# A message-passing kernel on one core: ten groups of source rows gathered from x and projected in place, with the projection stage written out

## What was changed

The first ten groups of four tiles (all seven of chunk 0 and three of chunk 1) gather rows of x instead of the table. These rows are projected where they lie, as ten more groups of the projection stage, after its 25; GpSimd waits for the table's saves only after them. Their sources are loaded, placed and made into indices ahead of the rest. The stage is written out without loops, with the preparation of chunks 0 and 1 and chunk 0's hidden layers between its groups, the latter in other PSUM banks. A partition now loads and saves four neighbouring rows (2 KB) rather than four rows of 512 B, in a ring of 8 slots instead of 4. The diff, cut to its core:

```diff
-RING = 4
+RING = 8
+SLOTS = NODE_GROUPS + 1
+RAW = 10
...
+        def raw(at, g):
+
+            return at in (0, 1) and at * GROUPS + g < RAW
...
+        def hidden_bank(at, n):
+
+            return (win_ps, upd_ps)[n % 2] if at == 0 else hid_ps[n % 2]
...
-            def save_group(g, ring):
+            def save_group(g):
 
                 sp.wait_ge(proj_copied, g + 1)
-                where = table[bass.ds(g * NG * P, NG * P), :].rearrange("(t p) f -> p t f", p=P)
-                sp.dma_start(where, proj[:, ring, :].rearrange("p (t f) -> p t f", f=P))\
-                  .then_inc(proj_saved[ring], 16)
+                row, ring = g * NG * P, g % RING
+                if g < NODE_GROUPS:
+                    sp.dma_start(table[row:row + NG * P, :].rearrange("(p t) f -> p (t f)", t=NG), proj[:, ring, :])\
+                      .then_inc(proj_saved[ring], 16)
...
+            sp.wait_ge(src_cleared, 1)
+            for p0, t0, n in sub_rows(0):
+                sp.dma_start(src_row[0][p0:p0 + n, :], src2[t0:t0 + n, :]).then_inc(src_loaded, 16)
...
+            def table_saved():
+
+                for ring in range(RING):
+                    pool.wait_ge(proj_saved[ring], 16 * (NODE_GROUPS // RING) + (32 if ring == 0 else 0))
...
             def chunk(k, b, at, norms):
                 c = 2 * k + b
                 pool.wait_ge(idx_ready, c + 1)
                 for g in range(groups_of(at)):
-                    if from_chunk(at, 2) and g in (0, 4):
-                        pool.wait_ge(msg_ready, GROUPS * (c - 2) + min(g + 4, GROUPS))
+                    if from_chunk(at, 2) and (g in (0, 4) or at == 2):
+                        pool.wait_ge(msg_ready, GROUPS * (c - 2) + (g + 1 if at == 2 else min(g + 4, GROUPS)))
 
 
                         pool.sem_inc(rows_free, 1)
+                    if at == 0 and g == 3:
+                        first_layer()
+                    if at == 1 and raw(at, g - 1) and not raw(at, g):
+                        table_saved()
+                    nodes = x if raw(at, g) else table
                     for v in tiles_of(at, g):
-                        pool.indirect_dma_start(rows[b][g][:, v - g * GT, :], None, table[:, :],
+                        pool.indirect_dma_start(rows[b][g][:, v - g * GT, :], None, nodes[:, :],
                                                 bass.IndirectOffsetOnAxis(ap=idx[b][:, v:v + 1], axis=0))\
                             .then_inc(gathered[b][g], 16)
...
+            def transpose_nodes(g):
+
+                if g < SLOTS:
+                    ring = g % RING
+                    pe.wait_ge(x_loaded[ring], 16 * (g // RING + 1) + (16 if g == NODE_GROUPS else 0))
+                    nodes = x_ring[:, ring, :, :]
+                else:
+                    b, i = divmod(g - SLOTS, GROUPS)
+                    pe.wait_ge(gathered[b][i], 16 * GT)
+                    nodes = rows[b][i][:, :, :]
+                if g >= 2:
                     pe.wait_ge(xT_copied, g - 1)
+                for i, n in enumerate(short(g)):
+                    last = nc.tensor.transpose(hid_ps[g % 2][:, i * P:i * P + n], nodes[0:n, i, :], ident[0:n, 0:n])
                 last.then_inc(xT_ready, 1)
 
...
+            def place_sources():
+
+                pe.wait_ge(const_pool, 7)
+                pe.wait_ge(src_cast, 1)
+                nc.tensor.matmul(row_ps[:, 0:V], src_f[:, :], row_select[:, :], start=True, stop=True)\
+                  .then_inc(src_placed, 1)
...
+            for g in range(SLOTS + RAW):
+                if g == 1:
+                    place_sources()
+                if g == 4:
+                    repeat_first_layer()
+                if g == 5:
+                    transpose_rows(0, 0, 0)
+                if g == 14:
+                    transpose_rows(0, 1, 1)
+                transpose_nodes(g)
+                if g == 1:
+                    pe.wait_ge(const_step, WUP)
+                if g >= 1:
+                    project_nodes(g - 1)
+                if g == 14:
+                    pe.wait_ge(const_pool, 12)
+                    pe.wait_ge(const_loaded, 16 * CONST_DMAS)
+                if 14 <= g < 22:
+                    hidden(0, 0, 0, (g - 14) // 4, (g - 14) % 4)
+            project_nodes(SLOTS + RAW - 1)
+            pe.wait_ge(xT_copied, SLOTS + RAW)
+            pe.wait_ge(proj_copied, SLOTS + RAW)
+            pe.wait_ge(const_step, CONST_STEPS)
+            pe.wait_ge(hid_copied, 8)
             for g in range(2):
                 edge_weights(0, 0, 0, g)
...
+            def load_x(g):
+
+                row, ring = g * NG * P, g % RING
+                if g >= RING:
+                    act.wait_ge(xT_ready, g - RING + 1)
+                if g < NODE_GROUPS:
+                    act.dma_start(x_ring[:, ring, :, :].rearrange("p t f -> p (t f)"),
+                                  x[row:row + NG * P, :].rearrange("(p t) f -> p (t f)", t=NG))\
+                       .then_inc(x_loaded[ring], 16)
...
+                if g >= SLOTS:
+                    b, i = divmod(g - SLOTS, GROUPS)
+                    nc.scalar.activation(rows[b][i][:, :, :].rearrange("p v f -> p (v f)"), w_ps[half][:, :],
+                                         ACT.Copy).then_inc(proj_copied, 1)
+                    return
...
+            for g in range(SLOTS + RAW):
+                copy_projected(g)
+                if g + RING < SLOTS:
+                    load_x(g + RING)
+                if g == 8:
+                    act.wait_ge(const_step, WUP)
+                    edge_squares(0)
+                    gaussians(0)
+                if g == 10:
+                    edge_norms(0)
+                if 14 <= g < 22:
+                    act.wait_ge(const_loaded, 16 * CONST_DMAS)
+                    silu(0, 0, g - 14, 0)
+                if g == 23:
+                    edge_squares(1)
+                    gaussians(1)
+                if g == 25:
+                    edge_norms(1)
             act.wait_ge(const_step, CONST_STEPS)
...
+            for g in range(SLOTS + RAW):
+                copy_xT(g)
+                if g == 1:
                     dve.wait_ge(wup_loaded, 64)
                     assert step(nc.vector.tensor_scalar(wup[:, :], wup_raw[:, :], 1.0 / math.sqrt(MUL), None,
                                                         ALU.mult)) == WUP
+                    settle()
+                if g == 4:
+                    edge_rows(0, 0, 0)
+                    repeat_w0()
+                if g == 7:
+                    edge_clips(0, 0, 0)
+                    edge_spans(0, 0, 0)
+                if g == 9:
+                    edge_sums(0, 0, 0)
+                if g == 11:
+                    edge_embedding(0, 0, 0)
+                    edge_units(0, 0, 0)
+                if g == 12:
+                    edge_one_hots(0, 0, 0)
+                    edge_rows(0, 1, 1)
+                if g == 16:
+                    edge_indices(0, 1, 1)
+                if g == 20:
+                    split_b2()
+                if g == 21:
+                    scale_wout()
+                if g == 22:
+                    edge_clips(0, 1, 1)
+                    edge_spans(0, 1, 1)
+                if g == 24:
+                    edge_sums(0, 1, 1)
+                if g == 27:
+                    edge_embedding(0, 1, 1)
             settle()
...
-                dve.wait_ge(gathered[b][g], 16 * GT * k + 16 * len(tiles_of(at, g)))
+                if raw(at, g):
+                    dve.wait_ge(proj_copied, SLOTS + GROUPS * at + g + 1)
+                else:
+                    dve.wait_ge(gathered[b][g], 16 * GT * k + 16 * len(tiles_of(at, g)))
                 dve.wait_ge(unit_ready, c + 1)
```

More of the change, by code:

```diff
@@ L45 @@
 assert GT == 4 and -(-LAST_TILES // GT) == 5 and 0 <= LAST_A - LAST_B <= 1 and LAST_A < T and CHUNKS % 2 == 0 and NODE_GROUPS % RING == 0 and LAG % 2 == 0
+assert RING % 2 == 0 and GROUPS < RAW < 2 * GROUPS and NG == GT
 def spread(ap, axis, n):
@@ L202, in build @@
         const_loaded = sem("const_loaded")
+        last_loaded = sem("last_loaded")
         const_pool = sem("const_pool")
@@ L215, in build @@
         rows_loaded = [sem(f"rows_loaded{b}") for b in range(2)]
+        src_cleared = sem("src_cleared")
+        src_loaded = sem("src_loaded")
+        src_cast = sem("src_cast")
+        src_placed = sem("src_placed")
         rows_ready = sem("rows_ready")
@@ L346, in load_rows @@
                     first = c * V + t0
-                    sp.dma_start(src_row[b][p0:p0 + n, :], src2[bass.ds(first, n), :]).then_inc(done, 16)
+                    if at != 0:
+                        sp.dma_start(src_row[b][p0:p0 + n, :], src2[bass.ds(first, n), :]).then_inc(done, 16)
                     sp.dma_start(dst_row[b][p0:p0 + n, :], dst2[bass.ds(first, n), :]).then_inc(done, 16)
@@ L370, in const @@
                 sp.dma_start(dst_ap, src_ap).then_inc(signal, 16)
-            def save_group(g, ring):
+            def save_group(g):
```

(263 more changed lines are left out.)

## The computation

```python
def reference(x, src, dst, edge_vec, edge_length, W_up0, W_up1, mlp_w0..2, mlp_b0..2, W_out0, W_out1):
    # x (12500, 128) f32; src, dst (400000,) int32, sorted by dst; E = 400000, MUL = 32
    Y1  = sqrt(3) * edge_vec / (norm(edge_vec) + 1e-12)
    emb = radial_embedding(edge_length)                  # (E, 8): gaussians of the clipped length
    h   = silu(emb @ mlp_w0 + mlp_b0)                    # (E, 64)
    h   = silu(h @ mlp_w1 + mlp_b1)
    w   = (h @ mlp_w2 + mlp_b2).reshape(-1, 4, 32)
    xs  = x[:, :32] @ W_up0 / sqrt(32)
    xv  = einsum('nmc,mk->nkc', x[:, 32:].reshape(-1, 32, 3), W_up1) / sqrt(32)
    ss, vv = xs[src], xv[src]                            # one row of 128 for every edge
    m0 = w[:, 0] * ss
    m1 = w[:, 1][:, :, None] * ss[:, :, None] * Y1[:, None, :]
    m2 = w[:, 2][:, :, None] * vv
    m3 = w[:, 3] * einsum('emc,ec->em', vv, Y1) / sqrt(3)
    msg_s = segment_sum(concat([m0, m3], 1), dst)
    msg_v = segment_sum(concat([m1, m2], 1), dst)
    out_s = msg_s @ W_out0 / sqrt(64)
    out_v = einsum('nmc,mk->nkc', msg_v, W_out1) / sqrt(64)
    return layernorm(x + concat([out_s, out_v.reshape(-1, 96)], 1) / 16)
```

## Where the time went without the edit

| | us |
|---|---|
| median of 3 runs | 3984.49 (3983.49 to 3984.84) |
| the profiled execution, its own time | 3978.5 |
| span in the profile | 3976.7 |
| GpSimd (POOL) busy | 2954.9 (74%) |
| TensorE (PE) busy | 3076.0 (77%) |
| VectorE (DVE) busy | 2664.5 (67%) |
| ScalarE (ACT) busy | 1225.0 (31%) |
| DMA queue of the gathers | 100000 packets, 205.00 MB |

### One profiled run, no edit

The page is one execution under the profiler, slowest core; times in us unless marked ns, Lnnn a source line. Parts: engine busy times, 40 slices in busy tenths (PEclk is TensorE's granted clock), DMA queues, the critical chain, the costliest instruction groups (busy, mean ns, idle before and its releaser), DMA issues. The chain is left out here.

```text
span 3976.7 us, 61948 instructions
## 1 busy us (share of the span) xinstructions
PE 3076.0 (77%) x15386; PEld 1989.8 (50%) x15386; DVE 2664.5 (67%) x7399; ACT 1225.0 (31%) x2031; POOL 2954.9 (74%) x3141
## 2 busy tenths in 40 slices
PE   6878777777777887777777777777787777777776
PEld 5555444444545555554445544555555445554444
DVE  5766666666666666666666666666666666666666
ACT  3323333332333232333333333333233323233332
POOL 3777777777777777777777777777777777777776
PEclk8998999999999889889999999998988999998998
DMA  7222222222222222222222222222222222222222
GB/s 223 60 59 59 57 59 63 62 63 63 62 62 63 63 62 63 63 61 63 63 62 63 63 61 62 63 63 62 63 63 61 63 63 63 63 62 62 62 63 55
DMA packets 244264, 262.14 MB, mean 66 GB/s; under 512 B 103845, under 2 KB 194106, under 8 KB 244106
## 3 DMA queue, kind: packets, MB, share of 16 engines
q0 software_dynamic: 100000, 205.00, 18.9%
q1 hardware_dynamic: 131320, 50.39, 4.9%
q10 hardware_dynamic: 12914, 6.40, 0.6%
HBM read 241.29 MB, written 26.61 MB: 67 GB/s over the span
## 5 line engine op out<-in xcount | busy, mean ns | idle before, releaser
L539 POOL DMA_INDIRECT rows<-projected,idx x3125 | 2950.3, 944 | 986.3 <-issue 951.2
L1117 DVE TENSOR_TENSOR dot<-rows,unit_ps 128x384 f32<-128x384 f32 x782 | 432.6, 553 | 1200.1 <-DMA rows<-projected,idx 1199.7
L872 ACT ACTIVATE h<-hid_ps,bias 128x448 f32<-128x448 f32 x896 | 567.4, 633 | 1919.8 <-PE hid_ps L647 1170.0
L660 PE MATMUL w_ps<-b_rows,ones_bf 128*128 128x512 bf16 x782 | 320.7, 410 | 864.6 <-DVE msg L1131 847.0
L680 PE MATMUL win_ps<-msg,one_hot 128*64 128x256 f32 x6250 | 937.9, 425 | 0.2 <-DVE msg L1131 0.2
L664 PE MATMUL w_ps<-w_diag,h 128*128 128x256 f32 x3128 | 916.3, 421 | 0.0
L664 PEld LDWEIGHTS w_ps<-w_diag,h 128*128 128x128 f32 x3128 | 659.8, 211 | 82.8 <-issue 0.3
L660 PEld LDWEIGHTS w_ps<-b_rows,ones_bf 128*128 128x128 bf16 x782 | 75.5, 97 | 1213.5 <-DVE msg L1131 799.5
L680 PEld LDWEIGHTS win_ps<-msg,one_hot 128*64 128x64 f32 x6250 | 410.9, 147 | 521.7 <-issue 419.5
L1125 DVE TENSOR_REDUCE dot_sum<-dot 128x128 f32<-128x384 f32 x782 | 455.6, 583 | 0.0
L1123 DVE TENSOR_TENSOR msg<-w_ps,rows 128x384 f32<-128x384 f32 x782 | 428.3, 548 | 0.0
(11 more groups left out here) (115 smaller groups left out, 1988.9 us busy)
## 6 DMA issues: line engine op xcount, KB each, us to landing
rows<-projected,idx POOLq DMA_INDIRECT x3125, 2.5
old_sum<-node_sum SPq DMA_DIRECT2D x112, 64.0 KB
node_sum<-new_sum SPq DMA_DIRECT2D x112, 64.0 KB
ln_in<-node_sum SPq DMA_DIRECT2D x98, 64.0 KB, 1.8
node_sum<-in_x SPq DMA_DIRECT2D x1, 6250.0 KB, 22.7
out_nodes<-ln_out SPq DMA_DIRECT2D x97, 64.0 KB
x_ring<-in_x ACTq DMA_DIRECT2D x24, 256.0 KB, 4.1
projected<-proj SPq DMA_DIRECT2D x24, 256.0 KB, 4.2
```

Of the source, the lines that this page charges most:

```text
L539: pool.indirect_dma_start(rows[b][g][:, v - g * GT, :], None, table[:, :], bass.IndirectOffsetOnAxis(ap=idx[b][:, v:v + 1], axis=0))\
L660: nc.tensor.matmul(bank[:, :], ones_bf[:, :], b2_rows[:, :, :].rearrange("p a f -> p (a f)"), start=True, stop=False)
L872: nc.scalar.activation(to[:, i * HCOL:(i + 1) * HCOL], hid_ps[n % 2][:, 0:HCOL], ACT.Silu, bias=bias01[:, layer:layer + 1]).then_inc(hid_c ...
L1117: nc.vector.tensor_tensor(dot[i][:, :, :, :], xv, spread(y, 3, MUL), ALU.mult).then_inc(msg_step, 1)
```

## On the chip

Change in run time: -0.42%.

| | before | after |
|---|---|---|
| median, 6 runs each | 3983.8 us (3983.32 to 3984.84) | 3967.91 us (3963.64 to 3968.79) |
| the profiled execution, its own time | 3978.5 us | 3963.64 us |
| span in the profile | 3976.7 us | 3961.9 us |

The ratio is 0.9958, with a 95% interval of 0.9945 to 0.9971: the kernel is 15.9 us faster where 42 us were forecast, and the time lies above the range. The two traced executions are quicker than these medians, by 5.3 us before and 4.3 us after, and 14.9 us apart.

A forecast was written before the change was run, and what follows sets the result against it. The prediction took GpSimd's chain of gathers to bound the kernel: they come forward by 44 us, less 2 us for the table's saves and the messages, so 3984.5 - 42 = 3942 us, with a range of 3934 to 3955.

The forecast's parts named there:

- 42 us were forecast: Whole kernel: gathers come forward by 44 us, 2 us taken off for table and messages; 3984.5 - 42 = 3942 us.
- The gathers bound the kernel, at 1.25 us each.: GpSimd: 3125 gathers from 55.7 to 3957.2 us, one every 1.25 us, bound the kernel; VectorE and TensorE keep pace.
- Forty gathers run during the stage, the first at about 10 us, with 2 to 3 us for the first-layer weights.: GpSimd in the stage: 40 gathers take 50 us, none removed or cheaper; sources ready at about 10 us.
- The table is saved by 62 us.: After the early gathers: the first gather from the table could start at about 62 us, against 106 us before.
- the forecast's other side: Stage held up by straight-line code or full DMA queues, table after 110 us: about 3995 us; slower by over 0.2%: 0.03.
- The 2 KB pieces were expected to help: Stage's DMA: 2 KB pieces should move faster than 512 B ones, though gathers of x add 2.6 MB.
- The messages follow, because GpSimd may run two chunks ahead; 2 us are taken off for them and the table together.: VectorE after the stage: about 3.6 us per message step against 5 us for four gathers, so it catches up.
- The messages start at 70 to 78 us.: VectorE: messages begin only after 35 projected groups, at 70 to 78 us.

## Looking back

### Why the prediction was wrong

The main cause: after the early gathers GpSimd waits 21.0 us, from 89 to 110 us, for the indices of chunk 2, by which its gathers find their rows (a chunk is 28 gathers, in seven groups of four). The forecast had nothing for this wait. VectorE makes the indices of a chunk only behind the first group's messages of the chunk before, so eight groups of messages must be done first, and messages start only when TensorE has projected all 35 groups. With that one index copy moved into chunk 0 the kernel was 23.5 us faster than before instead of 15.9; with chunk 3's moved too, 27.6 us (each against the kernel before on its own chip).

- *The gathers bound the kernel, at 1.25 us each.* Right. A gather took 944 ns before and after, and what the gathers gained behind their last long wait came back in the time. With chunk 2's indices made early, chunk 2's first gather came 12.6 us sooner, but chunk 3's, which then waited for its own indices, only 7.6 us (137.4 us against 145.0), and the time fell by 7.6 us.
- *Forty gathers run during the stage, the first at about 10 us, with 2 to 3 us for the first-layer weights.* Right, and even earlier: the first at 6.1 us, and the weights cost 2.3 us. A wait of 3.0 us for chunk 1's indices was not foreseen.
- *The table is saved by 62 us.* Too early: its first gather started at 69.3 us, after a wait of 7.9. (Nor did the forecast's other side come, a table saved only after 110 us.) The 2 KB pieces were expected to help; but it is mostly TensorE's work that paces the stage, and this grew. TensorE ended the table's 25 groups at 64.3 us, against 51.6 before: chunk 0's hidden layers and chunk 1's preparation, 11.3 us of matmuls, now lie between the groups. Around 31 to 36 us TensorE also waited 3.2 us for VectorE; then, from 36 to 42 us, its granted clock was 0.52, close to the lower of its two levels (1.2 GHz), and 1.00 again after that. One group's projection took 1.92 us there and 1.06 us at full clock; by that ratio the slow stretch cost an estimated 2 to 3 us. Without any gather from x the table was just as late, 69.7 us, and the kernel took 14.8 us more than before.

  On the pieces themselves the trace gives the expectation some right: the loads of x no longer hold TensorE after the first one (3.8 us in all, against 7.6), and between 20 and 40 us, in the half-microsecond slices with full queues, the DMA engines moved up to 418 GB/s against at most 347. The Trainium skill, "DMA: Bandwidth & Descriptors", section Specifications, gives 512 B as the smallest transfer that reaches line rate. These traces speak against it, since pieces of 512 B stayed at 347 GB/s or less with a DMA share of 1.00; but the size of the pieces was not changed alone.
- *The messages follow, because GpSimd may run two chunks ahead; 2 us are taken off for them and the table together.* This is the step that failed: 2 us were taken off where 20.7 were lost at chunk 2 and 7.6 at the table. The rate was right: from the first to the eighth group the messages took 26.0 us, 3.7 us each. The condition was wrong. The forecast looked at the buffers of the rows, which allow two chunks, and at the 0.9 us that GpSimd had waited for messages before. It overlooked the order on VectorE, by which chunk 2's indices need eight groups of messages. The kernel before hid this wait: indices at 113.6 us, first gather of chunk 2 at 125.9, so 12.3 us of slack. Without the wait, chunk 2's first gather would have followed at 89.3 us, 36.6 us earlier than before. It came 15.8 us earlier: the 12.3 us of slack and the 4.4 us by which the indices themselves came sooner, less 0.9 us from the indices' end to the gather.
- *The messages start at 70 to 78 us.* Nearly right for the first operation, 77.5 us, but its weights held the second until 80.8. The first group was done at 82.8 us, against 86.2 before. In the kernel before, these weights were ready at 75.9 us, but VectorE prepared chunk 1 until 83.8 us. With hidden layers and preparation in the stage and no early gathers, the weights were ready at 69.9 us; with them, ten more projected groups, one in 1.33 us at the end of the stage, put them off to 80.8 us. Hence the indices came only 4.4 us earlier.

The sum that holds: 49.6 us earlier at the first gather, less 2.3 for the weights, 3.2 in chunk 1, 7.6 at the table and 20.7 at chunk 2 (each beyond the usual 1.25 us from one gather to the next) leaves 15.8 us at chunk 2, where 15.9 were measured in the time. With eight groups gathered from x instead of ten, the wait for the table grew from 7.9 to 17.7 us and the kernel was not slower, 18.5 us under the one before. So the wait for the table cost nothing here: GpSimd would only have stood longer at chunk 2. Nor would early indices alone have brought the forecast 42 us: with those of chunks 2 and 3 both moved, GpSimd still waited 7.4 us for the table and 8.3 us at chunk 2, since the fifth group's messages, behind which chunk 2's indices were then made, came late too.

What stays open: the tail behind the start of the last gather was 19.5 us before, 21.0 after and 21.7 to 22.4 in the other four versions. Why it grew was not followed in the traces.

### What to carry to other kernels

When a stream that bounds a kernel is brought forward, list everything that releases it, index by index, and ask when each would have been ready without the stream: a wait that the profile does not show may only be hidden, and its slack (here 12.3 us), with whatever its own chain gains (here 4.4), caps the gain. Where the stream's control data are made in the consumer's program order, move them as far ahead as the stream. Work done early has a price if it lies on the chain to the first consumer: with two groups fewer gathered early this kernel was no slower.

### What the runs showed of the hardware

Issuing a gather did not get slower beside full DMA queues: from 20 to 40 us, with a DMA share of 0.97, GpSimd kept to one in 1.25 us but for two other instructions of its own, and the gathers of x landed after 3.2 us (median) against 2.5 us for those of the table.
